# Picking source rows on TensorE: four tiles a batch by feature in two float32r halves, in place of three by edge in three bf16 parts

**Profiler page.** The page is one execution under the profiler, slowest core; times in us unless marked ns, Lnnn a source line. Parts: engine busy times, 40 slices in busy tenths (PEclk is TensorE's granted clock), DMA queues, the critical chain, the costliest instruction groups (busy, mean ns, idle before and its releaser), DMA issues.

```text
span 6851.2 us, 109425 instructions
## 1 busy us (share of the span) xinstructions
PE 5975.5 (87%) x37052; PEld 4418.1 (64%) x37052; DVE 5191.0 (76%) x20792; ACT 2077.0 (30%) x3332; POOL 3202.3 (47%) x3178
## 2 busy tenths in 40 slices
PE   6999989999998887599999899984489999999993
PEld 5999978788786664366666666653256666666662
DVE  7999974788884335688788788867578788888876
ACT  3555544544554443111111111112111111111121
POOL 1122100000000002777777777754777777777763
PEclk9999999999999998799999999996799999999996
DMA  4233267787889992445445455461254454554552
GB/s 150 122 138 125 122 235 267 236 268 248 281 292 235 233 197 76 105 122 133 126 127 137 119 136 133 120 153 41 70 134 128 126 135 119 137 135 124 132 141 74
DMA packets 1154444, 1050.48 MB, mean 153 GB/s; under 512 B 466163, under 2 KB 1005261, under 8 KB 1149686
## 3 DMA queue, kind: packets, MB, share of 16 engines
q1 hardware_dynamic: 1052038, 825.59, 41.5%
q0 software_dynamic: 101904, 218.78, 12.4%
HBM read 587.40 MB, written 357.02 MB: 138 GB/s over the span
## 4 chain that ended last, share of the span: by engine, by line
POOL 41%; PE 24%; issue 15%; DVE 10%; DMA 7%; ACT 2%; SPq 1%; POOLq 0%; DVEq 0%; ACTq 0%
POOL arena L957 38%; PE PS L1348 14%; DMA arena<-counts 6%; PE PS L1276 4%; DVE arena L1803 4%; DVE arena L1805 2%; PE PS L1586 2%; POOL arena L965 2%; PE PS L1573 1%; ACT turned_pieces L1085 1%; POOL segment_terms L938 1%; PE PS L1375 1%; PE PS L1632 0%; PE PS L1476 0%; DMA segment_sums<-arena 0%
## 5 line engine op out<-in xcount | busy, mean ns | idle before, releaser
L957 POOL DMA_INDIRECT arena<-table,arena x2848 | 2756.7, 968 | 868.0 <-issue 867.4
L1586 PE MATMUL PS<-X,arena 128*128 128x396 bf16 x8928 | 1554.8, 331 | 0.0
L1586 PEld LDWEIGHTS PS<-X,arena 128*128 128x128 bf16 x8928 | 866.9, 97 | 629.3 <-issue 5.0
L1348 PE MATMUL PS<-count_pieces,node_halves 128*128 128x512 f32 (+1 forms) x4704 | 1086.8, 389 | 32.0 <-ACT count_pieces L1027 15.6
L2268 DVE TENSOR_SCALAR arena<-shift 128x128 bf16<-128x128 bf16 x9408 | 1054.8, 216 | 3.3
L1348 PEld LDWEIGHTS PS<-count_pieces,node_halves 128*128 128x128 f32 x4704 | 858.7, 190 | 205.8 <-issue 19.8
L1586 PE MATMUL PS<-arena 128*128 128x396 bf16 x5184 | 920.2, 330 | 0.0
L1573 PE MATMUL PS<-arena 128*128 128x132 f32 x6272 | 870.9, 298 | 9.8 <-ACT arena L1186 6.6
L1573 PEld LDWEIGHTS PS<-arena 128*128 128x128 f32 x6272 | 809.8, 203 | 62.7 <-ACT arena L1186 19.4
L1276 PE MATMUL PS<-arena 128*128 128x49 bf16 x7936 | 804.1, 279 | 24.8 <-DVE arena L1805 22.9
L1276 PEld LDWEIGHTS PS<-arena 128*128 128x128 bf16 x7936 | 776.5, 150 | 55.6 <-issue 46.3
(11 more groups left out here) (399 smaller groups left out, 4732.7 us busy)
## 6 DMA issues: line engine op xcount, KB each, us to landing
arena<-counts SPq DMA_DIRECT2D x315, 896.0 KB, 4.8
segment_sums<-arena SPq DMA_DIRECT2D x96, 2176.0 KB
counts<-arena SPq DMA_DIRECT2D x31, 3136.0 KB, 9.4
arena<-table,arena POOLq DMA_INDIRECT x2848
arena<-score_planes SPq DMA_DIRECT2D x98, 128.0 KB
vec<-edge_rows SPq DMA_DIRECT2D x192, 64.0 KB
arena<-counts SPq DMA_DIRECT2D x21, 448.0 KB, 3.3
arena<-table SPq DMA_DIRECT2D x2, 3332.0 KB
```

The costliest lines, as they stand in the source:

```text
L957: g_.indirect_dma_start(out=ring[n % RING][:, i, :], out_offset=None, in_=table_d[j][:, :], in_offset=bass.IndirectOffsetOnAxis(ap=other[: ...
L1348: last = t_.matmul(PS[:, 2 + g % 2, 0:w].rearrange("p (u r) -> p u r", r=CK), X2[:, blk, t, :], PC[:, n % 3, 0:units(g), b, :], start=(blk ...
L1586: last = t_.matmul(PS[:, 6 + p % 2, 0:SPLIT * SW], spots[p % 2][:, b, :], parts_of(b).rearrange("p t f -> p (t f)"), start=(b == 0), stop= ...
```

**Old kernel.**

| What | Value |
|---|---|
| Median of three runs | 6817.73 us (6814.52 to 6818.07) |
| The profiled execution: its own time, its span | 6853.0 us, 6851.2 us |
| PE busy | 5975.5 us, 87% of the span |
| PEld (weight loads) busy | 4418.1 us, 64% |
| DVE busy | 5191.0 us, 76% |
| POOL busy | 3202.3 us, 47% |
| ACT busy | 2077.0 us, 30% |
| DMA | 1050.48 MB, 153 GB/s mean |
| Chain that ended last | POOL 41%, of it the gathers of L957 38%; PE 24%; issue 15%; DVE 10%; DMA 7% |

**Computes.**

```python
N, E, H, FH = 6250, 200000, 4, 32      # nodes, edges (sorted by dst), heads, features of a head

def _gat(x, src, dst, W, a_src, a_dst, b):
    xw = (x @ W).reshape(n, H, FH)
    al_s = einsum('nhf,hf->nh', xw, a_src)
    al_d = einsum('nhf,hf->nh', xw, a_dst)
    e = leaky_relu(al_s[src] + al_d[dst], 0.2)
    m = segment_max(e, dst, num_segments=n)
    ee = exp(e - m[dst])
    den = segment_sum(ee, dst, num_segments=n)
    alpha = ee / den[dst]
    out = segment_sum(alpha[:, :, None] * xw[src], dst, num_segments=n)
    return out.reshape(n, H * FH) + b

def _L3_gnn_ref(x, edge_index, W1, ..., W2, ...):
    ...                                   # self loops are appended to src and dst
    h = elu(_bn(_gat(x, src, dst, W1, a1_src, a1_dst, b1), g1, beta1))
    h = elu(_bn(_gat(h, src, dst, W2, a2_src, a2_dst, b2), g2, beta2))
    return h

h = maximum(_layernorm(x), 0);  x = x + _L0_gnn_ref(h, ...)    # GCN
h = maximum(_layernorm(x), 0);  x = x + _L1_gnn_ref(h, ...)    # sum of neighbours
h = maximum(_layernorm(x), 0);  x = x + _L2_gnn_ref(h, ...)    # gated, a GRU cell
h = maximum(_layernorm(x), 0);  x = x + _L3_gnn_ref(h, ...)    # two attention layers, above
```

**Patch.** Four tiles of every batch, the first of a layer too, are picked, and 28 are gathered (before: 29, and 32 in the first batch). The table's 128 features are held as two float32r halves (the rounded value and the rest), not as three bf16 parts of 132 columns. The halves are now the stationary operand and the one-hots of all four tiles (512 edges, float32r) the moving one, so 2 x 49 matmuls of 512 columns add up 128 features by 512 edges in one PSUM bank; the one-hots are written three blocks to a semaphore, into a ring of 12 blocks. ScalarE copies the result to SBUF, and four more matmuls turn it back and at once form the four source logits: their moving operand is the identity with the source coefficients, by head, beside it (132 columns, float32). ScalarE copies these rows into the ring, where VectorE added up parts before. The order on TensorE, ScalarE and VectorE changes: the segment sums of the batch before are cut into six groups ahead of the turning back and five behind it, three of the 17 groups of one-hots are multiplied ahead of the weights, and VectorE writes one-hots between its weighing steps. The scores now come after three quarters of the one-hots of the segments, and the two waits of the gathers on picks (PAUSES) are gone.

```diff
@@ -62,8 +62,12 @@
     TILES = BATCHES * BT
     RING = 3
-    SLOTS_OF_PICKS = 2
-    PAUSES = (10, 20)
+    PICKS = 4
+    SPOT_GROUP = 3
+    SPOT_SLOTS = 4
+    SPOT_GROUPS = -(-NB // SPOT_GROUP)
+    AHEAD_OF_WEIGHTS = 3
+    FIRST_SUMS = 6
     LOW = OT + NB - 1
     CB = 7
     NCB = NB // CB
@@ -201,27 +207,30 @@
         onehot = AR(19720, BT * P).rearrange("p (g d) -> p g d", d=P)
         out_rows = AR(23816, 4352).rearrange("p (g r) -> p g r", r=RW)
-        PA = 31
-        parts3 = (X[:, :, :].rearrange("p b f -> p (b f)")[:, 0:PA * 198].bitcast(bf16).rearrange("p (b t f) -> p b t f", t=SPLIT, f=SW),
-                  AR(28168, (NB - PA) * 198).bitcast(bf16).rearrange("p (b t f) -> p b t f", t=SPLIT, f=SW))
-        spots = [AR(13056 + 3136 * t, 3136).bitcast(bf16).rearrange("p (b e) -> p b e", e=P) for t in range(SLOTS_OF_PICKS)]
-        work3 = [AR(21488 + 924 * t, 924).rearrange("p (b f) -> p b f", f=SW) for t in range(2)]
-        def parts_of(b):
-            return parts3[b >= PA][:, b - PA * (b >= PA), :, :]
-        PARTED = [slice(b, min(b + 7, hi)) for lo, hi in ((0, PA), (PA, NB)) for b in range(lo, hi, 7)]
-        def parted(blk):
-            home = blk.start >= PA
-            return parts3[home][:, blk.start - PA * home:blk.stop - PA * home, :, :]
+        XB = NB // 2
+        x_halves = nc.alloc_sbuf_tensor_at("x_halves", [P, XB, HALF, D], f32r, offset=X_at)
+        row_halves = rounded("row_halves", [P, NB - XB, HALF, D], 28168)
+        spots = rounded("spots", [P, SPOT_SLOTS * SPOT_GROUP, PICKS * P], 13056)
+        by_feature = AR(39280, PICKS * P)
+        turn_back = AR(39792, SW)
+        source_col = AR(39924, 2)
+        def half_of(b, t):
+            return row_halves[:, b - XB, t, :] if b >= XB else x_halves[:, b, t, :]
+        HALVED_ROWS = [slice(b, min(b + 7, hi)) for lo, hi in ((0, XB), (XB, NB)) for b in range(lo, hi, 7)]
+        def halves_of(blk, t):
+            if blk.start >= XB:
+                return row_halves[:, blk.start - XB:blk.stop - XB, t, :]
+            return x_halves[:, blk, t, :]
@@ -326,10 +335,8 @@
         hots = [shift[:, :].bitcast(bf16), corner[:, :].bitcast(bf16), hot_at[:, 0, :], hot_at[:, 1, :]]
-        source_in = [vec[:, 2 * t:2 * t + 2, :].bitcast(bf16) for t in range(2)]
-        block_at = shift[:, :].bitcast(bf16).rearrange("p (t e) -> p t e", t=2)
-        third_source = hot_at
-        third_at = corner[:, 0:P // 2].bitcast(bf16)
+        source_in = vec[:, :, :].bitcast(bf16)
+        block_at = hot_at[:, :, :].rearrange("p x e -> p (x e)")
         gate_b = sb("gate_b", [P, 2, 3], f32)
         gate_sum = sb("gate_sum", [P, 2], f32)
@@ -501,29 +508,13 @@
             width = min(PER_BANK, NB - PER_BANK * c)
             return PS[:, c % 7, 0:width * (RW + 1)].rearrange("p (b f) -> p b f", f=RW + 1)
-        def picks(k):
-            return 3 if k >= 1 else 0
-        def picked_ahead(j, k):
-            return sum(picks(x) for x in range(BATCHES)) * j + sum(picks(x) for x in range(k))
         def gathered(k):
-            return BT - picks(k)
+            return BT - PICKS
         def rows_through(n):
             return sum(gathered(x % BATCHES) for x in range(n % RING, n + 1, RING))
-        def picked_to(j, k):
-            return (BATCHES - 1) * j + k
-        def part_count(j, c):
-            return len(PARTED) * j + c
         def sums_bank(k, g):
@@ -668,6 +659,9 @@
                     sp.wait_ge(s["segs_stored"], 16 * (4 + 4 * H))
                     sp.dma_start(places, place_d).then_inc(s["segs_loaded"], 16)
                     sp.dma_start(other, other_d).then_inc(s["segs_loaded"], 16)
+                    for x in range(2):
+                        sp.dma_start(source_col[:, x:x + 1], a[f"L3_gnn_a{x + 1}_src"].rearrange("h (f o) -> (h f) o", o=1))\
+                          .then_inc(s["segs_loaded"], 16)
                 sp.wait_ge(s["bias_set"], 16 * NB * (j + 1))
@@ -690,24 +684,19 @@
                     sp.dma_start(plane_in[n % 2].rearrange("p (c e) -> p c e", c=2)[:, :, 0:P], plane_d[k])\
                       .then_inc(s[f"terms_in{n % 2}"], 16)
                 def sources(k):
-                    i = picked_to(j, k)
-                    before = (j, k - 2) if k > 2 else (j - 1, BATCHES - 3 + k)
-                    need(sp, "pick_hot", picked_ahead(*before) + 1 if i >= 3 else 0)
-                    if picks(k) == 3 and i >= 3:
-                        sp.wait_ge(s["pick_hot"], picked_ahead(*before) + 3)
-                    for t in range(picks(k)):
-                        row = 1 + BT * k + BT - picks(k) + t
-                        home = source_in[i % 2][:, t, :] if t < 2 else third_source[:, i % 2, :]
-                        sp.dma_start(home, list_d[row, P:LW].bitcast(bf16).partition_broadcast(P))\
-                          .then_inc(s[f"source_in{i % 2}"], 16)
+                    n = BATCHES * j + k
+                    need(sp, "pick_hot", SPOT_GROUPS * (n - 1) + 1 if n else 0)
+                    row = 1 + BT * k + BT - PICKS
+                    sp.dma_start(source_in, list_d[row:row + PICKS, P:LW].bitcast(bf16).partition_broadcast(P))\
+                      .then_inc(s["sources_in"], 16)
+                sources(0)
                 load_chunk(0)
-                sp.wait_ge(s["far_clear"], 2)
                 sources(1)
-                sources(2)
                 store_chunk(0)
                 terms(0)
                 terms(1)
+                sp.wait_ge(s["far_clear"], 2)
+                sources(2)
                 for k in range(BATCHES):
                     n = BATCHES * j + k
                     by_tile = sums_d[BT * k * P:BT * (k + 1) * P, :].rearrange("(t e) w -> e t w", e=P)
@@ -733,10 +722,10 @@
                     if k == BATCHES - 2:
...
-                        sp.wait_ge(s["rows_picked"], picked_ahead(j, BATCHES))
+                        sp.wait_ge(s["pick_used"], SPOT_GROUPS * BATCHES * (j + 1))
                         sp.dma_start(TAB, table_d[j].rearrange("(b p) f -> p b f", p=P)).then_inc(s["table_stored"], 16)
-            sp.wait_ge(s["rows_picked"], picked_ahead(1, BATCHES))
+            sp.wait_ge(s["pick_used"], SPOT_GROUPS * BATCHES * 2)
             sp.dma_start(X[:, :, :].rearrange("p b f -> p (b f)"), xs_d).then_inc(s["x_moved"], 16)
             for c in range(NCB):
                 blk = slice(CB * c, min(CB * c + CB, NB - 1))
@@ -944,16 +933,13 @@
                                           in_offset=bass.IndirectOffsetOnAxis(ap=first_idx[:, q:q + 1], axis=0))\
                       .then_inc(s["first_rows"], 16)
                 if j == 0:
-                    pool.wait_ge(s["segs_loaded"], 32)
+                    pool.wait_ge(s["segs_loaded"], 64)
                 for k in range(BATCHES):
                     n = BATCHES * j + k
                     if k >= RING:
                         pool.wait_ge(s["seg_sums"], GPB * (n - RING + 1))
                     for i in range(gathered(k)):
                         t = BT * k + i
-                        if k >= RING and i in PAUSES:
-                            pool.wait_ge(s["pick_used"], picked_ahead(j, k - 1) + PAUSES.index(i) + 1)
                         g_.indirect_dma_start(out=ring[n % RING][:, i, :], out_offset=None, in_=table_d[j][:, :],
                                               in_offset=bass.IndirectOffsetOnAxis(ap=other[:, t:t + 1], axis=0))\
                           .then_inc(s[f"rows_in_{n % RING}"], 16)
@@ -1168,19 +1154,17 @@
                 act.wait_ge(s["table_ready"], XG * (j + 1))
                 act.wait_ge(s["x_moved"], 16)
-                for blk in PARTED:
-                    c_.activation(parted(blk)[:, :, 0, :], TAB[:, blk, 0:SW], ACT.Copy).then_inc(s["part_hi"], 1)
-                for c, blk in enumerate(PARTED):
-                    act.wait_ge(s["rest"], part_count(j, c + 1))
-                    c_.activation(parted(blk)[:, :, 1, :], work3[c % 2][:, 0:blk.stop - blk.start, :], ACT.Copy)\
-                      .then_inc(s["part_mid"], 1)
-                def take_sums(n):
-                    for b in range(2):
-                        need(act, f"sums_stored{b}", 16 * stores_ahead(n, b))
-                        need(act, f"far_in{b}", 16 * ((n + 1 - b) // 2))
-                    for g in range(0, BT, PER_BANK):
-                        m = GPB * n + g // PER_BANK
+                for blk in HALVED_ROWS:
+                    c_.activation(halves_of(blk, 0), TAB[:, blk, 0:D], ACT.Copy).then_inc(s["part_hi"], 1)
+                def take_sums(n, groups):
+                    if groups.start == 0:
+                        for b in range(2):
+                            need(act, f"sums_stored{b}", 16 * stores_ahead(n, b))
+                            need(act, f"far_in{b}", 16 * ((n + 1 - b) // 2))
+                    for u in groups:
+                        g = PER_BANK * u
+                        m = GPB * n + u
```

(221 more changed lines are left out.)

1 line of the change is left out of this document (removed).

**After the run.** New time over old: 1.0065, so slower.

The changed kernel takes 6861.15 us (median of 4 runs, 6853.72 to 6862.86) against 6816.69 us before: a ratio of 1.0065, 95% interval 1.005 to 1.008. It is 44 us slower, where 6695 us and a gain of 122 us were forecast. The profiled execution took 6853.72 us with a span of 6851.8 us. The one of before had been unusually long beside its timed runs (6853.0 against 6817 us), so the two spans differ by 0.6 us only; the last experiment comes back to this.

The account below looks back on a forecast made before the run. GpSimd's gathers were taken to bound the attention layers, TensorE and VectorE following close behind. Removing 104 gathers saves 132 us, less 10 us lost in waits: 6695 us predicted, range 6660 to 6790.

Parts of the forecast that it names:

- The gathers of GpSimd set the pace: In the attention layers, GpSimd's gathers run back to back at 1.27 us each, 36.9 us for a batch of 29.
- 104 gathers fewer are worth 132 us: On GpSimd, 104 gathers taken out at 1.27 us each save 132 us; the new pace is 35.6 us a batch.
- TensorE keeps up: In each batch, TensorE needs some 32.5 us, with 98 picking matmuls at 22.2 us, under the new pace of 35.6.
- 10 us of the gain lost in waits around scores and weights: In the attention layers, little room for waits around scores and weights takes 10 us off the gain.
- VectorE keeps up with 0.32 us a one-hot: On VectorE, 49 one-hots of 512 columns at about 0.32 us cost 15.6 us a batch, against 16.5 before.
- The strongest way to slower: VectorE's wide one-hots at 0.58 us each make it need 40 us a batch, about 7120 us; slower overall 0.12.

Follow-up runs that it names:

- the last experiment: The kernel before with its 128-wide bf16 one-hots cut to 63 columns past the first two of each layer: 6803.77 us against 6814.68, ratio 0.9983.

**Why the prediction was wrong.**

6695 us were forecast, 122 us less than before; the kernel took 6861.15 us, 44 more.

**The gathers of GpSimd set the pace: right.** GpSimd issued gathers back to back and between them waited 2.4 us in all for anything else. With one gather less a batch the changed kernel took 6735.89 us, 125 us less, and 92 gathers of 1.322 us are 122.

**104 gathers fewer are worth 132 us: this step failed, on what the remaining ones cost.** The count was right. But the step went on to "28 x 1.27 = 35.6 us a batch" and so took a gather's price as fixed, while the change replaced what runs beside it. Measured, a gather takes 1017 ns busy and 0.30 of issue, 1.322 us, and a batch of 28 takes 37.0 us, as long as 29 did.

**The main cause of the slowdown** is that VectorE's one-hots of 512 float32r columns, 0.358 us each (1720.8 us / 4802) and 49 in each batch, hold up the gathers that GpSimd issues beside them: 1.085 us for a gather under one-hots against 0.944 for one that meets none. Over all 2744 gathers that is 198 us above 0.945 us each. The 128-wide bf16 one-hots of the kernel before cost its timed runs about 20 us (11 us came back when they were cut to 63 columns, and 9 us of gather time were still lost then), or 31 by its trace without nine rare long gathers. The 104 gathers taken out are worth 104 x (0.945 + 0.305) = 130 us. So the sum is -130 + 198 - 20 = +48 us, or +37 with the 31; measured, +44.

It was tested from both sides. With the one-hots cut to 255 columns and all else kept, the gathers took 973 ns and the kernel 6738.51 us, 123 us less. With each wide one-hot split in four of 128 columns the gathers took 946 ns, undisturbed, though VectorE was busy 99% of a window of 800 us in the first layer (and then set a slower pace of its own, 7324.49 us). So it is neither VectorE's load nor TensorE's float32r reads, but what one instruction does to a gather: among one-hots of one input, its width. Width is not the whole of it: 256-wide one-hots by an instruction with two inputs in SBUF lengthened the gathers to 1229 ns and the kernel to 7433.72 us. That the two engines share a path into SBUF fits all of these and is inferred.

**TensorE keeps up: right, with its sizes a little off.** The picking matmuls took (1169.6 + 1158.7) us / 9604 = 0.242 us, not 0.227, 23.8 us a batch where 22.2 were forecast. There was room for it: TensorE was busy 723.8 of 800 us inside the first layer, and the gathers waited 2.4 us for it in all. With one gather less a batch they ran at 35.7 us a batch and waited 4.9 us in all, so the pace of 35.6 us was within reach.

**10 us of the gain lost in waits around scores and weights: did not happen as told.** The gathers ran through those waits.

**VectorE keeps up with 0.32 us a one-hot: right in kind.** It took 0.358 us, 17.6 us a batch where 15.6 were forecast, and VectorE was busy 640.4 of 800 us. The strongest way to slower, wide one-hots at half rate with VectorE setting the pace at 7120 us, did not occur. The slowdown came by VectorE all the same, not by its own busy time but by what its instructions did to GpSimd. The rows shown ahead of the prediction had no pairing of gathers with what VectorE did at the time; the trace of before had it, with nine gathers of 3.9 to 5.3 us, each beside a run of 49 one-hots.

The Trainium skill, "SBUF — State Buffer", section "Who interferes with whom", names the mechanism as a rule: tensor_scalar and cast can take the port pair that GpSimd needs to write descriptors. By that rule the forecast should have had a rival in which fewer gathers each get dearer. The trace agrees that they do, but by 0.14 us for a gather under 512-wide one-hots and not at all under 128-wide float32r ones (944 ns).

**What to carry to other kernels.**

Where gathers issued by GpSimd set the pace, price a change to VectorE by what a single instruction does to one gather, not only by VectorE's busy time: sort the gathers of the trace by what VectorE runs during them. Here one 512-wide float32r one-hot in place of four 128-wide ones saves VectorE 12.6 us a batch (30.15 to 17.56) and costs each of 28 gathers 0.07 us, 2.0 us a batch, where a gather taken out is worth 1.27. And before a count is multiplied by a price, ask whether the change leaves the price alone.

**What the runs showed of the hardware.**

- The mean of all gathers by the width of the float32r TENSOR_SCALARs of the batch: 128 columns 946 ns, 255 columns 973, 256 columns 976, 512 columns 1017. In the last, gathers that meet none take 944 ns and those over 90% under them 1085.
- In the kernel before, a run of 49 bf16 TENSOR_SCALARs of 128 columns (5.09 us) held a gather up until 0.12 us after the run's end, 4.84 us in all. Nine of 1407 gathers that met such runs took 3.9 to 5.3 us; the median is 0.944 us. What decides it is open.
- A SCALAR_TENSOR_TENSOR with both inputs in SBUF is worse, at 0.40 us for 256 columns (1903.6 us / 4704): gathers rose to 1229 ns on average, and to 2.88 us at most. The Trainium skill, "SBUF — State Buffer", section "Who interferes with whom", states that a VectorE instruction with two SBUF inputs contends with a GpSimd instruction that reads SBUF, but infers that tensor_tensor does not stall a DMA, since it takes the read side only and descriptor writing needs the write side. A gather takes its row numbers from SBUF, and its 1229 ns agree with the first; carried over to this two-input instruction and these gathers, the inference does not hold, and the measurement decides. TENSOR_TENSOR of 1.21 us with one input in PSUM left them at 0.946 us there.
- A 128-wide TENSOR_SCALAR takes 0.154 us with float32r output and 0.112 us with bf16 output (1054.8 us / 9408), both from bf16.
- A profiled execution can be off in the very thing that is studied: the one of the kernel before took 6853.0 us beside timed runs of 6817 us, and 34 us of it lie in nine long gathers.
